# Down projection of a ternary feed-forward layer by seven block products in two halves of the inner dimension

### Which function is being tuned?

```python
xn = layernorm(x)
x = x + attention(xn, Wq, Wk, Wv, Wo) + ffn(xn, gate_w, up_w, down_w, gate_s, up_s, down_s)

def ffn(x, gate_w, up_w, down_w, gate_s, up_s, down_s):   # HIDDEN = 2048, INTER = 5632
    g = jnp.einsum('th,ih->ti', xf, gate_w) * gate_s
    u = jnp.einsum('th,ih->ti', xf, up_w) * up_s
    hdn = jax.nn.silu(g) * u
    out = jnp.einsum('ti,hi->th', hdn, down_w) * down_s
```

### Which lines change?

The 44 inner tiles are split in two parts of 22. After the gate and up units of a part, 8 down units per part and half make 256 x 1024 blocks by the seven products, each 11 tiles deep (`PP`). The hidden values `H` are kept for one part only, with the four blocks 11, 21, 12, 22 in the places that the scheme wants, and three further sums of them, made by VectorE (`h_sums`). The first part's results are stored to `res_scr`; the second part's are added to them in DRAM by accumulating transfers on GpSimd's queue (`res_add`), between the weight loads. The first down unit of each part (`enters`, four of them) has an order of its own, as its last tile of hidden values is still being made. The background tasks move: part of the T tasks now run beside s units, the "S" sums and the last step of the T tasks go from VectorE to ScalarE, and 4 normalized token tiles go through DRAM (`xn_scr`). The scratch space of the GpSimd transfers is set to 4096.

```diff
-    nc = bass.Bass("TRN2", target_bir_lowering=False)
+    nc = bass.Bass("TRN2", target_bir_lowering=False, dynamic_dma_scratch_size=4096)
...
-    dn_w = din("dn_w", [NDT, 128, IFF])
+    dn_w = din("dn_w", [NDT, 2, 128, IFF // 2])
...
-    NP1 = NIT // 2
+    PP = NIT // 4
+    NDU = NDT // 2
     funits = [("c", 0, 0, m, tc) for tc in range(2) for m in "gu"]
-    funits += [("s", 0, a, m, 0) for a in range(1, NP1) for m in "gu"]
-    funits += [("d", 0, h, "d", 0) for h in range(NDT)]
-    funits += [("s", 1, a, m, 0) for a in range(NP1) for m in "gu"]
-    funits += [("d", 1, h, "d", 0) for h in range(NDT)]
+    for half in range(2):
+        for part in range(2):
+            funits += [("s", half, a, m, part) for a in range(PP * part, PP * (part + 1))
+                       for m in "gu" if half or a]
+            funits += [("d", half, x, "d", part) for x in range(NDU)]
     NU = len(funits)
     kind_f = [u[0] for u in funits]
...
+    enters = [U for U in range(NU) if kind_f[U] == "d" and kind_f[U - 1] == "s"]
+    DA0, DB0, DA1, DB1 = enters
+    GB0, Q1, GB1 = DA0 + NDU, DB0 + NDU, DA1 + NDU
...
+        elif U in enters:
+            tags = tail + [(U, "4"), (U, "3"), (U, "2"), (U, "5"), (U, "1")]
         else:
-            tags = [(U, 0, 0)] + ([(U - 1, "7"), (U - 1, "6")] if tail else [])
-            tags += [(U, j, tc) for j in range(3) for tc in range(2) if (j, tc) != (0, 0)]
+            tags = [(U, "4"), (U, "3"), (U, "2")] + tail + [(U, "5"), (U, "1")]
+        if U == NU - 1:
+            tags += [(U, "7"), (U, "6")]
...
+    for j in range(4):
+        task_at[DA0 + 2 * j] = ("T", 12 + j)
+        task_at[DB0 - 1 + 2 * j] = ("T", 8 + j)
+        task_at[DB0 + 2 * j] = ("L", 12 + j)
+        task_at[DA1 + 2 * j] = ("T", 20 + j)
+    for j in range(5):
+        task_at[GB0 + 7 + 3 * j] = ("T", j)
+    for j in range(7):
+        task_at[Q1 + 1 + 3 * j] = ("T", (5, 6, 7, 16, 17, 18, 19)[j])
+        task_at[GB1 + 1 + 3 * j] = ("T", 24 + j)
+    task_at[DB1] = ("T", 31)
...
+            HX = sb("f_hx", [128, PP * 7 * 512], BF16, st)
+            H = HX[:].rearrange("p (a b c) -> p a b c", b=7, c=512)
+            HB = {"11": 0, "21": 1, "12": 2, "22": 3}
...
+            def right(U, product):
+                if kind_f[U] == "s":
+                    return {"4": X21, "3": X12, "2": X11, "5": X22, "1": P1, "7": P5, "6": P4}[product]
+                return H[:, :, {"4": 1, "3": 2, "2": 0, "5": 3, "1": 6, "7": 5, "6": 4}[product]]
...
+                    def res_add(U, w):
+                        if 0 <= U < NU and kind_f[U] == "d" and funits[U][4] == 1:
+                            e.wait_ge(s_fa, fin_a[(U, w)])
+                            e.wait_ge(s_rs[w], 16 * (put_no[U] + 1))
+                            e.dma_start(out=res_at(U, w), in_=ro[w], accum_op=ALU.add
+                                        ).then_inc(s_ra[w], 16)
+
+                    for U, (kd, half, x, m, part) in enumerate(funits):
...
+                        else:
+                            e.wait_ge(s_grp, after[(U - 2, "3")])
+                            e.wait_ge(s_i2, quad_no[U - 2])
+                            e.wait_ge(s_i3, quad_no[U - 2])
+                        dst = pair_of(U).rearrange("p t a b -> p t (a b)")
+                        for j in range(2):
+                            if kd == "d":
+                                src = dn_w[2 * x + j, part]
                             else:
...
+                                src = gu_w[2 * x + j, "gu".index(m)]
+                            e.dma_start(out=dst[:, j], in_=src
+                                        ).then_inc(s_w[2 * buf_of(U)[0] + j], 16)
+                        res_add(U - 2, "21")
+                        res_add(U - 3, "11")
+                        res_add(U - 3, "22")
+                        res_add(U - 2, "12")
+                    for V in (NU - 2, NU - 1):
+                        res_add(V, "21")
+                        res_add(V - 1, "11")
+                        res_add(V - 1, "22")
+                        res_add(V, "12")
+                    res_add(NU - 1, "11")
+                    res_add(NU - 1, "22")
...
+                    def res_store(U, w):
+                        if funits[U][4] == 0:
+                            e.wait_ge(s_fa, fin_a[(U, w)])
+                            e.dma_start(out=res_at(U, w), in_=ro[w]).then_inc(s_rs[w], 16)
...
+                        if U in enters:
+                            L = 2 * PP * half + PP * (part + 1) - 1
+                            t.wait_ge(s_hd, 3 * L)
                             bank_free(U, 0)
-                            product(bank(U, "21")[:], w2[:, 8:16], X21, True, False)
-                            if x < 2:
+                            product(bank(U, "21")[:], w2[:, n:2 * n], right(U, "4"), True, False, 0, n - 1)
+                            tail_of(U - 1)
+                            bank_free(U, 1)
+                            product(bank(U, "12")[:], w1[:, 0:n], right(U, "3"), True, False, 0, n - 1)
+                            t.wait_ge(s_hd, 3 * L + 2)
+                            product(bank(U, "21")[:], w2[:, n:2 * n], right(U, "4"), False, False,
+                                    n - 1, n).then_inc(s_grp, 1)
+                            product(bank(U, "12")[:], w1[:, 0:n], right(U, "3"), False, False,
+                                    n - 1, n).then_inc(s_grp, 1)
+                            t.wait_ge(s_hd, 3 * L + 3)
+                        else:
+                            if kd == "s" and x < 2:
+                                t.wait_ge(s_xs, (13, 34)[half])
+                            bank_free(U, 0)
+                            product(bank(U, "21")[:], w2[:, n:2 * n], right(U, "4"), True, False
+                                    ).then_inc(s_grp, 1)
+                            if kd == "s" and x < 2:
                                 t.wait_ge(s_xs, (14, 34)[half])
                             bank_free(U, 1)
...
+                            product(bank(U, "12")[:], w1[:, 0:n], right(U, "3"), True, False
+                                    ).then_inc(s_grp, 1)
+                        t.wait_ge(s_s4, quad_no[U])
+                        t.wait_ge(s_i1, quad_no[U])
+                        product(bank(U, "21")[:], two(sum1_of(U))[:, 1], right(U, "2"), False, True
+                                ).then_inc(s_grp, 1)
+                        if seven(U - 1) and U not in enters:
+                            tail_of(U - 1)
...
+                        t.wait_ge(s_sd, seed_no[(U, "E")])
+                        product(bank(U, "12")[:], two(sum1_of(U))[:, 0], right(U, "5"), False, True
+                                ).then_inc(s_grp, 1)
...
+                        t.wait_ge(s_i3, quad_no[U])
+                        product(bank(U, "11")[:], sum3_of(U).rearrange("p (a b) -> p a b", b=128),
+                                right(U, "1"), False, False).then_inc(s_grp, 1)
...
+                    k_tokens(7)
+                    tail_of(NU - 1)
...
+                    def down(U, w):
+                        h = 2 * funits[U][2] + int(w in ("21", "22"))
+                        a.wait_ge(s_grp, done_at(U, w))
+                        V = max((V for V in down_no if V < U), default=U)
+                        if V < U:
+                            a.wait_ge((s_rs, s_ra)[funits[V][4]][w], 16 * (put_no[V] + 1))
+                        sc = c_nds if w == "22" else c_ds
+                        a.activation(ro[w], bank(U, w)[:], AF.Identity, scale=sc[:, h:h + 1]
+                                     ).then_inc(s_fa, 1)
...
+                    def h_sums(V):
+                        n = sums_of[V]
+                        h = H[:, funits[V][2] % PP]
+                        v.wait_ge(s_fv, fin_v[(V, "22")] if V > 3 else fin_v[(3, 1)])
+                        v.tensor_tensor(h[:, 4:6], h[:, 0:2], h[:, 2:4], ALU.add).then_inc(s_hd, 1)
+                        v.wait_ge(s_hd, 3 * n + 1)
+                        v.tensor_tensor(h[:, 1:3], h[:, 1:3], h[:, 0:4:3], ALU.subtract
+                                        ).then_inc(s_hd, 1)
+                        v.tensor_tensor(h[:, 6], h[:, 0], h[:, 3], ALU.add).then_inc(s_hd, 1)
...
+                        if U in enters:
+                            final(U - 1, "11")
+                            final(U - 1, "22")
+                            h_sums(U - 1)
```

More of the change, by code:

```diff
@@ L74, in build_program @@
     res_scr = scratch("res_scr", [NDT, 128, TOWN], F32)
+    xn_scr = scratch("xn_scr", [4, 128, D], BF16)
     root = ExitStack()
@@ L146, in done_at @@
             return after[(V, which)]
-        if kind_f[V] == "d":
-            return after[(V, 2, which)]
         return after[(V, {"21": "2", "12": "5", "11": "7", "22": "6"}[which])]
     fin_a, fin_v = {}, {}
[L152 to L161, removed]
+    for U, (kd, half, x, m, part) in enumerate(funits):
+        if kd == "c":
```

(205 more changed lines are left out.)

669 lines of the change are left out of this document (269 added, 400 removed).

### Where does the old version spend its time?

The page is one execution under the profiler, slowest core; times in us unless marked ns, Lnnn a source line. Parts: engine busy times, 40 slices in busy tenths (PEclk is TensorE's granted clock), DMA queues, the critical chain, the costliest instruction groups (busy, mean ns, idle before and its releaser), DMA issues. The chain is left out here.

```text
span 2988.3 us, 48872 instructions; the slowest of 8 cores (2979.2 to 2988.3 us)
## 1 busy us (share of the span) xinstructions
PE 2911.2 (97%) x17348; PEld 1480.4 (50%) x17348; DVE 1554.4 (52%) x2200; ACT 1138.1 (38%) x1262; POOL 439.6 (15%) x508
## 2 busy tenths in 40 slices
PE   5999999999999999999999999999988999999998
PEld 3444444444444444444444445445445566666663
DVE  6667766545436666666434345546656433333222
ACT  4222222233222222232122213222256668788880
POOL 0000001100001011101000012323310221111123
PEclk9999999999999999999999999999999999999999
DMA  7788877688888767776689757768742554443257
GB/s 174 168 173 173 176 170 148 142 172 181 182 188 173 190 141 180 159 179 139 161 206 232 194 174 271 253 227 314 262 141 78 147 127 117 114 96 79 72 135 205
DMA packets 137561, 508.87 MB, mean 170 GB/s; under 512 B 15600, under 2 KB 15984, under 8 KB 121968
## 3 DMA queue, kind: packets, MB, share of 16 engines
q0 software_dynamic: 49392, 158.88, 32.7%
q1 hardware_dynamic: 81600, 315.42, 31.8%
q10 hardware_dynamic: 6336, 31.46, 2.9%
HBM read 564.42 MB, written 79.69 MB: 216 GB/s over the span
## 5 line engine op out<-in xcount | busy, mean ns | idle before, releaser
L494 PE MATMUL f_pb<-hdnT,f_raw 128*128 128x512 bf16 x2816 | 611.0, 379 | 0.0
L1506 ACT ACTIVATE keep<-a_psc 128x1024 bf16<-128x1024 f32 x544 | 555.4, 1024 | 143.1 <-PE a_psc L1478 118.1
L421 PE MATMUL f_pb<-keep 128*128 128x512 bf16 x2064 | 469.3, 381 | 3.6 <-DVE keep L767 3.6
L494 PEld LDWEIGHTS f_pb<-hdnT,f_raw 128*128 128x128 bf16 x2816 | 274.8, 98 | 328.5
L1457 PEld LDWEIGHTS a_pv<-vaug,keep 128*128 128x128 bf16 x4352 | 290.7, 98 | 134.9 <-issue 22.3
L1457 PE MATMUL a_pv<-vaug,keep 128*128 128x129 bf16 x4352 | 338.7, 220 | 6.8 <-DVE keep L1634 6.1
L1478 PE MATMUL a_psc<-qw,kT 128*128 128x512 bf16 x1088 | 325.6, 381 | 6.4 <-PEq L1029 4.8
L421 PEld LDWEIGHTS f_pb<-keep 128*128 128x128 bf16 x2064 | 202.5, 98 | 249.4 <-issue 7.7
L421 PE MATMUL f_pb<-keep,f_raw 128*128 128x512 bf16 x1360 | 307.4, 379 | 1.7 <-DMA f_raw<-gu_w 1.7
L1112 PE MATMUL k_pg<-keep 128*128 128x512 bf16 x1280 | 283.0, 379 | 1.9 <-PEq L293 1.9
L554 ACT ACTIVATE f_arena<-f_pb,c_gs 128x512 bf16<-128x512 f32 x133 | 91.1, 687 | 466.1 <-PE f_pb L421 445.9
(11 more groups left out here) (152 smaller groups left out, 3131.6 us busy)
## 6 DMA issues: line engine op xcount, KB each, us to landing
f_raw<-gu_w POOLq DMA_DIRECT2D x174, 512.0 KB, 8.0
keep<-tern SPq DMA_DIRECT2D x140, 512.0 KB, 6.3
f_xw<-at_w SPq DMA_DIRECT2D x64, 1024.0 KB, 11.2
f_xw<-x_perm SPq DMA_DIRECT2D x32, 1024.0 KB, 11.8
f_raw<-dn_w POOLq DMA_DIRECT2D x64, 512.0 KB, 8.7
qw<-tern SPq DMA_DIRECT2D x48, 512.0 KB, 4.8
res_scr<-keep SPq DMA_DIRECT2D x32, 512.0 KB, 8.0
xq_scr<-keep SPq DMA_DIRECT2D x32, 512.0 KB, 13.5
```

The source lines that it names most:

```text
L421: mm = t.matmul(out, wt[:, dt, :], xb[:, dt, :], start=(fresh and dt == 0), stop=(last and dt == 7), skip_group_check=True)
L494: mm = t.matmul(bank(U, tc)[:], wt[:, it, :], hdnT[:, j * 16 + it, tc * 512:(tc + 1) * 512], start=(j == 0 and it == 0), stop=(j == 2 and ...
L1506: a.activation(pp[n % 4][:], psc[n % 2][:], AF.Exp).then_inc(s_exp, 1)
```

### What were the times without the change?

| what | value |
|---|---|
| time, median of 3 runs | 2989.91 us (2989.78 to 2993.29) |
| the profiled execution, slowest core | span 2988.3 us |
| spans of the 8 cores | 2979.2 to 2988.3 us |
| TensorE matmuls (PE), busy | 2911.2 us, 97% |
| TensorE weight loads (PEld), busy | 1480.4 us, 50% |
| VectorE (DVE), busy | 1554.4 us, 52% |
| ScalarE (ACT), busy | 1138.1 us, 38% |
| GpSimd (POOL), busy | 439.6 us, 15% |
| HBM read, written | 564.42 MB, 79.69 MB |

### What did the forecast say?

TensorE was taken to bound the kernel where the change acts. The sum was 2989.9 - 76.4 (matmuls) + 6 (seams) - 3 (way back to gate) + 2.5 (end) + 3 (stray waits) = 2922 us, range 2908 to 2952.

### Did it help?

The kernel now needs 1.7% more time.

The changed kernel is slower. It took 3037.2 and 3046.3 us, against 2990.65 us (median of 4 runs) for the kernel before: ratio 1.017, 95% interval 1.0151 to 1.0189, which is 3042 us. Two more runs, 3085.3 and 3253.0 us, in which one die ran at a lower clock, are left out of the ratio, as such runs are in all that follow. The profiled execution spans 3044.7 us on its slowest core; the eight cores span 3012.6 to 3044.7 us, all at a mean granted clock of 0.986 to 0.990, where the kernel before had 0.997.

The account below looks back on a forecast made before the run.

Parts of the forecast that it names:

- What is removed: Down projection: one product in eight goes, 352 of 2816 matmuls at 217 ns each, saving 76.4 us.
- The adding transfers stay hidden behind a down unit of 16.7 us: Down stages that add: transfers landing in 6.4 us, like the attention's, are shorter than a 77-matmul unit, so cost nothing.
- The weight loads: Beside down units: loads of 8.7 us are shorter than the new unit of 16.7 us, so they stay hidden.
- VectorE and ScalarE are busy for half and a third of the stretch, so the rest fits: From 600 to 780 us: with VectorE and ScalarE only partly busy, the new additions fit beside the matmuls.
- stray waits: ScalarE's fuller queue: occasional waits were expected to add 3 us.
- The seams: Four entries to down stages: waits for VectorE's finals and sums and ScalarE's copy, 1.5 us each, 6 us in all.
- the way from a down unit back to a gate unit: Turn from down to gate stage: should lose less than its 4.0 us; counted as 3 us saved.
- The end of the feed-forward part: After the last unit: nothing covers the last copy and seeds, adding 2 to 3 us.
- The strongest way to the other side: GpSimd's queue: transfers issued one by one, weights some 1 us late for each of 118 units, 3040 us; slower had chance 0.07.

### Why was the prediction wrong?

The prediction was 2922 us, 68 us less than before; the kernel took 3042 us, 51 us more. The main cause: ScalarE, which works through its queue in order, became late for TensorE in two ways at once, and each lateness also cost clock. With both taken away (the second part stored plainly instead of added, and 19 of the 20 token tasks beside gate and up units cut to 8 of 2048 features without the square root) the kernel took 0.982 of the time before, 2937 us; with only the first 1.0084, with only the second 1.0031.

- **What is removed (right).** 2464 matmuls instead of 2816, 76.4 us at 217 ns. The kernel with both causes removed is 54 us faster than before, and TensorE's busy time is 2842.7 us against 2911.2, 68.5 us less; so the saving is real and most of it can be seen.
- **The adding transfers stay hidden behind a down unit of 16.7 us (wrong, the first failed step).** They were priced by the 6.4 us of the attention's additions, which add into SBUF and in another stage. They took 17.7 us to land, longer than a unit, and each result buffer is free for ScalarE only when its transfer has landed: on the slowest core it waited for landings for 197 us, 154 us of them in the two stages that add, and its later copies came late to TensorE. As plain stores from the same place they land after 12.1 us, ScalarE waits for 71 us in these stages (its slowest core), the two stages fall from 175 and 174 to 159 and 153 us, and the kernel by 26 us (63 us where the token tasks were light too). Over the first of the stages the transfer engines had a share of 0.96 to 1.00 with adding and 0.84 to 0.86 without. The weight loads were mispriced too: the 8.7 us are of 512 KB, the new ones are 704 KB and landed after 13.9 us, but no wait of TensorE for them is seen.
- **VectorE and ScalarE are busy for half and a third of the stretch, so the rest fits; stray waits 3 us (wrong, the second failed step).** That share says nothing of where in the queue an operation stands. The change put 20 token tasks beside gate and up units, in ScalarE's queue ahead of the copy that each next product waits for. Each needs a square root between two silus, so two table loads of 1.28 us (50 loads in the trace against 8 before), and passes of 2.1 us. The three gate stages that hold them lost 14, 14 and 17 us in waits and took 275 to 279 us; with light tasks and plain stores they took 257. Cutting only the table loads gave back 23 us, cutting the tasks 42 us (33 and 79 us where nothing was added); of what is not table loads, ScalarE's passes and VectorE's part were not separated. The Trainium skill, "ScalarE: Activation LUTs", What ACT_TABLE_LOAD costs, states 1283 ns for a load, in which this trace agrees (1.28 us), and a further drain of about 1380 ns for a switch of sets, which the timeline does not show: the load at 596.03 us follows the pass before it, which ended at 596.01, and the silu starts at 597.32.
- **The clock (missing in the sum).** After waits of TensorE of some microseconds (2.1 to 10.5 us in the feed-forward part of the slowest core) its granted clock fell to the lower level (1.2 GHz), and the next matmuls took twice as long: 8 of them 3.57 us after a wait of 3.58, and 1.89 before it. Per core it stood there for 75 us on average, against 19 before, and half of the additional 56 us is lost, 28 us; 33.4 us is what the busy time of the slowest core shows. With both causes taken away it fell to 31 us. So this loss came with the waits and is no cause of its own.
- **The seams (right mechanism, too small).** Estimated 6 us for the four entries to down stages. Three of them took 2.1 us (0.90 for the seed, 0.44 for the sums, 0.73 for the copy), up to 2.7 on one core; the second took 3.6 to 6.2 us, where VectorE's seed came later; in all 9.9 to 12.6 us per core. The 3 us that the way from a down unit back to a gate unit was to save came: with both causes taken away TensorE idled for at most 0.5 us (mean of the cores) in each gate stage.
- **The end of the feed-forward part (too small).** Estimated 2 to 3 us: after the last matmul 10.5 us passed on the slowest core before the next phase's first (8.1 to 14.2 over the cores), against 1.9 before, and TensorE waited for 1.4 us for the last seed. With plain stores the gap was 5.7 to 6.7 us. That the rest is the wait for the last transfers to land was not tested.
- **The strongest way to the other side.** The prediction saw 3040 us if GpSimd's transfers went one after the other and weights came late. That the measured 3042 us is so near is chance, as the mechanism was another: three additions are issued in 2.66 us, and TensorE waited for weights for 1.2 us in all.

Where the token tasks stood before, beside down units, they were no better placed for this kernel: with 8 of them moved back to down units where nothing is added, it took 1.0297 of the time before, 38 us more than the changed kernel. The gate stages gave back some 2 us a task, but the down stages that took them over grew by 16 and 11 us: plain stores landed after 16.7 instead of 11.5 us, and ScalarE also waited for the token tasks' own results and, in one of the two stages, for their single buffer. The change thus shortened just those stages that had been the room for background work. Why the two causes are more than additive (26 and 42 us, together 105) was not settled. The stage lengths show a small part of it: with the table loads taken away the two stages that add grew by 5 us, and by 1 us where they stored plainly.

### What carries over to other kernels?

When a stage gets shorter, price what ran in its shadow again: transfers and background tasks do not get shorter with it, and the time in which they must end is the new, shorter unit. For an engine that works in order and feeds the critical one, read what stands ahead of each release in its queue, table loads among it, instead of its busy share. Price an adding transfer by a run of it under the load of its stage, and ask when its source buffer is needed again.

### What did the runs show of the hardware?

- An adding transfer of 256 KB to DRAM landed after 17.7 us (median), a plain one from the same queue and place after 12.1 us, with the transfer engines' share over the stage at 0.96 to 1.00 and 0.84 to 0.86. The adding transfers went as records of 2 KB at 178 ns each (median), the plain ones as half as many records of 4 KB at 160 ns (median of the last down stage): the page of the profile counts 54000 packets on GpSimd's queue with adding and 49904 without. The Trainium skill, "DMA: Bandwidth & Descriptors", SWDGE vs HWDGE vs iDMA, has accumulation during a transfer as a thing of GpSimd's transfers alone; here too all 64 went through GpSimd's queue.
- A switch of ScalarE's function and back took 2.56 us of its queue (two loads of 1.28 us), here around a square root of 128 values that itself took 0.29 us.
